# Own rows of the edges completed in place in the second stage of a four-layer graph network on one core

**Profiler page.** How to read it: one execution, slowest core, us unless ns; L and a number is a source line. 1 busy time by engine, 2 the same in 40 slices (tenths; PEclk the granted TensorE clock), 3 DMA queues, 4 the chain that set the end, 5 groups by cost and what they waited for, 6 DMA issues and landing times. The chain is left out here.

```text
span 2955.0 us, 46915 instructions
## 1 busy us (share of the span) xinstructions
PE 2300.4 (78%) x12335; PEld 1635.0 (55%) x12335; DVE 2169.9 (73%) x8340; ACT 1820.2 (62%) x3724; POOL 2156.6 (73%) x1745
## 2 busy tenths in 40 slices
PE   3999999999999999777852554554788888587784
PEld 2767766766666666666651444442465656444442
DVE  3777777777777778666642666657899999778886
ACT  2887887877777776444431665553588888633331
POOL 5999999889999995667765555548766775357775
PEclk9999999999999999889975777777999999888786
DMA  3433322222222211344444555534555555301110
GB/s 70 100 103 111 113 86 81 80 63 60 59 63 64 64 50 40 45 48 47 50 46 101 169 170 164 174 113 129 161 168 186 196 192 178 111 25 34 36 37 25
DMA packets 289694, 281.66 MB, mean 95 GB/s; under 512 B 52607, under 2 KB 201455, under 8 KB 289450
## 3 DMA queue, kind: packets, MB, share of 16 engines
q1 hardware_dynamic: 233049, 227.61, 25.5%
q0 software_dynamic: 56400, 51.26, 9.8%
HBM read 137.89 MB, written 142.34 MB: 95 GB/s over the span
## 5 line engine op out<-in xcount | busy, mean ns | idle before, releaser
L610 POOL TENSOR_TENSOR rn<-chv,mhalf 128x8 f32<-128x8 f32 (+3 forms) x429 | 757.8, 1781 | 342.8 <-DVE chv L1523 143.5
L871 PE MATMUL pm<-Wf,gT 128*128 128x128 f32 x3936 | 484.7, 283 | 76.1 <-ACT gT L1045 76.1
L871 PEld LDWEIGHTS pm<-Wf,gT 128*128 128x128 f32 x3936 | 471.6, 198 | 92.8 <-ACT gT L1045 79.9
L1049 ACT ACTIVATE oB<-ub,ynm 128x128 f32<-128x128 f32 x492 | 227.4, 489 | 145.6 <-DMA table_y<-oB 145.6
L839 PE MATMUL pm3a<-w_n,Wf 128*128 128x512 f32 x492 | 264.5, 619 | 21.4 <-ACT gT L1045 21.1
L839 PE MATMUL pm3b<-w_n,Wf 128*128 128x512 f32 x492 | 251.2, 592 | 0.0
L804 PE MATMUL pT<-ident,w_xh 128*128 128x128 f32 x1032 | 172.5, 293 | 59.9 <-DVE w_xh L1391 20.3
L1128 ACT ACTIVATE w_n<-pT,cols 128x512 f32<-128x512 f32 x123 | 95.5, 777 | 190.7 <-PE pT L804 190.7
L804 PEld LDWEIGHTS pT<-ident,w_xh 128*128 128x128 f32 x1032 | 127.0, 149 | 136.8 <-issue 64.3
L1045 ACT ACTIVATE gT<-pm3a,bf1c 128x512 f32<-128x512 f32 x246 | 166.9, 678 | 30.5 <-PE pm3a L839 30.5
L1385 DVE SCALAR_TENSOR_TENSOR rn<-chs,rn 128x4 f32<-128x4 f32 x127 | 22.3, 176 | 206.7 <-POOL rn L610 206.7
(11 more groups left out here) (313 smaller groups left out, 6417.6 us busy)
## 6 DMA issues: line engine op xcount, KB each, us to landing
table_y<-oB SPq DMA_DIRECT2D x97, 256.0 KB, 2.0
xin<-in_x_dram SPq DMA_DIRECT2D x66, 256.0 KB, 2.8
table_c<-oA SPq DMA_DIRECT2D x65, 256.0 KB, 2.1
out_dram<-s2b SPq DMA_DIRECT2D x65, 256.0 KB, 2.0
xin<-table_y SPq DMA_DIRECT2D x34, 256.0 KB, 4.2
xin<-table_b SPq DMA_DIRECT2D x34, 256.0 KB, 2.8
table_b<-s2b SPq DMA_DIRECT2D x33, 256.0 KB
w_hraw<-in_x_dram SPq DMA_DIRECT2D x32, 256.0 KB, 2.7
```

The source lines that it names most:

```text
L610: return POOL.tensor_tensor(out, in_, mhalf[:, 0:in_.shape[-1]], ALU.pow)
L871: mm = pe.matmul(pm4[:, r * D:(r + 1) * D], gT[:, c, r * P:(r + 1) * P], Wf2[:, c, :], start=(c == 0 and r == 0), stop=(c == 3), skip_grou ...
L1049: return A.activation(oB[:, ou % 2, r, :], ub[:, ou % 2, r, :], ACT.Identity, scale=ynm[:, (s - 1) % 2, 0, r:r + 1], bias=ynm[:, (s - 1) % ...
```

**Starting point.**

| what | before |
|---|---|
| median of 3 runs | 2956.51 us (2947.04 to 2959.2) |
| the profiled execution, its span | 2956.7 us, 2955.0 us |
| busy PE, DVE, ACT, POOL (whole span) | 78%, 73%, 62%, 73% |
| accumulating transfers of `q.add` (x25), start of first and last | 1170.0 us, 1569.8 us |
| accumulating scatters of `q.put` (x100), start of first and last | 1183.2 us, 1580.9 us |
| stage 2: first load of node rows, last store to `table_b` | 1584.6 us, 1971.9 us |
| stage 3: first load of node rows from `table_b` | 2069.5 us |
| busy in 1300 to 1400 us (edge steps): PE, DVE, ACT, POOL | 78.92, 64.62, 46.31, 69.03 us |
| busy in 1500 to 1600 us (end of stage 1): PE, DVE, ACT, POOL | 30.66, 30.09, 18.21, 58.81 us |
| busy in 1800 to 1900 us (beats): PE, DVE, ACT, POOL | 55.46, 65.54, 59.13, 56.83 us |
| data moved in 1300 to 1400 us, in 1800 to 1900 us | 49 GB/s (DMA share 0.42), 180 GB/s (0.61) |
| granted clock of PE in the same two stretches | 0.90, 0.76 |

**Task.**

```python
edge_index = jnp.stack([src, dst])
x = _layernorm(x + _L0_gnn_ref(x, edge_index, edge_attr_128, ...))   # GIN with an FFN, messages relu(xn[src] + attr)
x = _layernorm(x + _L1_gnn_ref(edge_index, x, 50000, L1_gnn_eps))    # (1 + eps) * X, plus a segment_sum over X[col]
x = _layernorm(x + _L2_gnn_ref(x, edge_index, ...))                  # GIN with a batch norm over all nodes
x = _layernorm(x + _L3_gnn_ref(x, edge_index, ...))                  # attention over the edges, segment softmax

def _L1_gnn_ref(edge_index, X, num_nodes, eps):
    row, col = edge_index[0], edge_index[1]
    neigh = jax.ops.segment_sum(X[col], row, num_segments=num_nodes)
    return (1.0 + eps) * X + neigh
```

**Modification.** In stage 1 the edge groups no longer write `oB` and no longer add it to Y with an accumulating transfer; the edge part of Y stays zero until the scatters of `q.put`, which are as before, less the wait for that addition. In stage 2, the first seven beats each take four own groups (the seventh takes one): the sums are loaded from Y, DVE computes `X * (2 + eps) + sums` in place in `X`, and SP stores the result to Y. The gathers from Y wait for all 25 of these stores. The edge groups enter at beats 8 + 5j/3 (8 to 48) instead of 2j (0 to 48); own rows are taken from `X`. Node rows are loaded into a ring of 5 pairs of buffers instead of 3, loads are issued five pairs ahead, and gathers have a ring of 3 instead of 2, issued ahead of the inverse root of the same beat.

```diff
@@ -51,6 +51,10 @@
 SPARE = N + EP
 BEATS = NG // 2
 BEATS_ALL = BEATS + 4
+E_BEATS = [8 + 5 * j // 3 for j in range(EG)]
+E_AT = {t: j for j, t in enumerate(E_BEATS)}
+OWN = 4
+IN_RING = 5
 LN3, LN1, LNE, LN2 = (slice(4 * k, 4 * k + 4) for k in range(4))
 
 
...
@@ -77,8 +81,9 @@
         self.rows = stage(0, BEATS)
         self.norm = stage(1, BEATS)
         self.gram = stage(2, BEATS)
-        self.width = 16 if t % 2 == 0 else 8
-        self.edge = lambda lag: (t - lag) // 2 if (t - lag) % 2 == 0 and 0 <= (t - lag) // 2 < EG else None
+        self.width = 16 if t in E_AT else 8
+        self.edge = lambda lag: E_AT.get(t - lag)
+        self.own = range(OWN * t, min(OWN * t + OWN, EG))
 
 
 class Step2:
...
@@ -240,9 +245,11 @@
         same4 = [f(t) for t in (xin[:, 0], xin[:, 1], gr[:, 0], gr[:, 1])]
         sums2 = [w["h"][:], w["xh1"][:]]
         open_i = f(w["msg"][:]).bitcast(I32)[:, 0:NG * R].rearrange("p (g r) -> p g r", g=NG)
-        rows_in = [[t[:, 0], t[:, 1]] for t in (xin, at, oA)]
+        fed = gT[:].rearrange("p c (r d) -> p c r d", r=R)
+        rows_in = [[t[:, 0], t[:, 1]] for t in (xin, at, oA, fed[:, 0:2], fed[:, 2:4])]
         rows_out = [[t[:].rearrange("p (b r d) -> p b r d", b=2, r=R)[:, b] for b in range(2)] for t in wide.values()]
-        own_in = [w["xb"][:], w["xc"][:]]
+        own_in = [w[n][:] for n in ("xb", "xc", "x1", "xh2")]
+        gr3 = [gr[:, 0], gr[:, 1], w["hraw"][:]]
         srcn, sum2 = [w["h"][:], w["xh1"][:]], [w["f0"][:], w["f1"][:]]
         gt2, h_junk = [w["n2"][:], w["r"][:]], f(w["xhs"][:])
 
...
@@ -407,9 +414,10 @@
 
         l1 = Steps("l1_", "same count far dup away mul idx", "sum", "rows")
         l1_added, l1_keys = pair("l1_added"), pair("l1_keys")
-        b_loaded, b_stored = [[sem("b_%s%d" % (n, k)) for k in range(3)] for n in ("loaded", "stored")]
-        o_loaded, e_got, base_added = pair("o_loaded"), pair("e_got"), sem("base_added")
-        b_st, b_var, b_pow, b_nm, b_rm = sem("b_st"), sem("b_var"), sem("b_pow"), sem("b_nm"), sem("b_rm")
+        b_loaded, b_stored = ([sem("b_%s%d" % (n, k)) for k in range(c)] for n, c in (("loaded", IN_RING), ("stored", 3)))
+        o_loaded, o_stored, own_sum = pair("o_loaded"), sem("o_stored"), sem("own_sum")
+        e_got = [sem("e_got%d" % k) for k in range(3)]
+        b_st, b_var, b_pow, factor = sem("b_st"), sem("b_var"), sem("b_pow"), Steps("b_", "nm rm")
         b_norm, b_gram, own_st, own_norm = sem("b_norm"), sem("b_gram"), sem("own_st"), sem("own_norm")
         e_st, e_norm, e_ts, e_td = sem("e_st"), sem("e_norm"), sem("e_ts"), sem("e_td")
         mid, wide_ones = Steps("mid_", "scan g gt", "mm", "h square"), sem("wide_ones")
...
@@ -523,11 +530,12 @@
                 for c in range(2):
                     g = 2 * p + c
                     row = LAST if g == NG - 1 else g * G
-                    sp.dma_start(rows_in[p % 3][c], rows4(Y[row:row + G, :])).then_inc(b_loaded[p % 3], 16)
-
-            def own_load(j):
-                ge(sp, own_norm, j - 1)
-                sp.dma_start(own_in[j % 2], edge4(Y[N + j * G:N + j * G + G, :])).then_inc(o_loaded[j % 2], 16)
+                    sp.dma_start(rows_in[p % IN_RING][c], rows4(Y[row:row + G, :])).then_inc(b_loaded[p % IN_RING], 16)
+
+            def own_load(t):
+                for j in Beat(t).own:
+                    ge(sp, own_sum, j - OWN + 1)
+                    sp.dma_start(own_in[j % OWN], edge4(Y[N + j * G:N + j * G + G, :])).then_inc(o_loaded[t % 2], 16)
 
             def beat(q):
                 if q.norm is not None:
...
@@ -535,15 +543,16 @@
                     sp.wait_ge(b_norm, p + 1)
                     for c in range(2):
                         store_rows(sp, xB, Group(p, c, "N"), rows_out[p % 3][c][:, :, 0:D]).then_inc(b_stored[p % 3], 16)
-                if q.t + 2 < BEATS:
-                    rows_load(q.t + 2)
-                j = q.edge(-2)
-                if j is not None:
-                    own_load(j)
+                    if p + IN_RING < BEATS:
+                        rows_load(p + IN_RING)
+                for j in q.own:
+                    sp.wait_ge(own_sum, j + 1)
+                    sp.dma_start(edge4(Y[N + j * G:N + j * G + G, :]), X[:, j * R:j * R + R, :]).then_inc(o_stored, 16)
+                own_load(q.t + 1)
 
             own_load(0)
-            rows_load(0)
-            rows_load(1)
+            for p in range(IN_RING):
+                rows_load(p)
             for t in range(BEATS_ALL):
                 beat(Beat(t))
 
...
@@ -695,41 +704,34 @@
                         for b in range(2):
                             pool.wait_ge(y_stored[b], Y_N[b])
 
-                    pool.wait_ge(base_added, 16 * (k + 1))
                     ge(pool, l1_added[1 - k % 2], 16 * R * ((k + 1) // 2))
                     for r in range(R):
                         POOL.indirect_dma_start(Y, bass.IndirectOffsetOnAxis(ap=sums_at[:, k % 2, r:r + 1], axis=0),
                                                 sums2[k % 2][:, r, :], None, bounds_check=SPARE + G - 1,
                                                 compute_op=ALU.add).then_inc(l1_added[k % 2], 16)
 
-                if q.add is not None:
-                    k = q.add
-                    j = EG - 1 - k
-                    pool.wait_ge(y_made, NG + k + 1)
-                    pool.wait_ge(y_zero, 16 * (EG + 1))
-                    ge(pool, l1_added[(k - 1) % 2], 16 * R * ((k + 1) // 2))
-                    POOL.dma_start(edge4(Y[N + j * G:N + j * G + G, :]), oB[:, k % 2], accum_op=ALU.add).then_inc(base_added, 16)
-
             for s in range(STEPS + 2):
                 step(Step(s))
 
             def beat(q):
                 t = q.t
-                if t < BEATS:
-                    pool.wait_ge(b_var, 5 * (t + 1))
-                    ge(pool, b_rm, t - 1)
-                    ge(pool, own_norm, min(t // 2, EG))
-                    ge(pool, e_norm, min(t // 2, EG))
-                    inverse_root(rn[:, t % 2, 0, 0:q.width], vv[:, 0:q.width]).then_inc(b_pow, 1)
                 for lag, tiles in ((-2, (0, 1)), (-1, (2, 3))):
                     j = q.edge(lag)
                     if j is not None:
                         row_gather(j, tiles)
+                if t < BEATS:
+                    normed = len([b for b in E_BEATS if b <= t - 2])
+                    pool.wait_ge(b_var, 5 * (t + 1))
+                    ge(pool, factor["rm"], factor.at("rm", t - 1))
+                    ge(pool, own_norm, normed)
+                    ge(pool, e_norm, normed)
+                    inverse_root(rn[:, t % 2, 0, 0:q.width], vv[:, 0:q.width]).then_inc(b_pow, 1)
 
             def row_gather(j, tiles):
-                ge(pool, e_norm, j - 1)
+                pool.wait_ge(o_stored, 16 * EG)
+                ge(pool, e_norm, j - 2)
                 for r in tiles:
-                    gather(gr[:, j % 2, r, :], Y, news_i[:, j * R + r:j * R + r + 1], e_got[j % 2])
+                    gather(gr3[j % 3][:, r, :], Y, news_i[:, j * R + r:j * R + r + 1], e_got[j % 3])
 
             pool.wait_ge(news_got, 16 * ET)
             pool.wait_ge(xA_made, EG)
...
@@ -738,7 +740,6 @@
                 pool.wait_ge(l1_added[b], ADDED[b])
             pool.wait_ge(l1["sum"], EG)
             pool.wait_ge(l1["count"], l1.at("count", EG))
-            row_gather(0, range(R))
             for t in range(BEATS_ALL):
                 beat(Beat(t))
 
...
@@ -1087,16 +1088,12 @@
                     act.wait_ge(te_done, u + 1)
                     ge(act, ma_made, u)
                     A.activation(f(w["ms"][:]), pG[:], ACT.Identity, bias=col["b1"], scale=col["g1"]).then_inc(ms_made, 1)
-                if ou is not None:
+                if ou is not None and ou < NG:
                     act.wait_ge(ynm_made, s)
-                    if ou < NG:
-                        ge(act, y_stored[ou % 2], 16 * (ou // 2))
-                    else:
-                        act.wait_ge(y_stored[ou % 2], Y_N[ou % 2])
-                        ge(act, base_added, 16 * (ou - NG - 1))
+                    ge(act, y_stored[ou % 2], 16 * (ou // 2))
                     y_rows([0])
                 gelu(2)
-                if ou is not None:
+                if ou is not None and ou < NG:
                     y_rows([1])
                 gelu(3)
                 if q.turn is not None:
...
@@ -1133,22 +1130,23 @@
             def beat(q):
                 if q.norm is not None:
                     p = q.norm
-                    act.wait_ge(b_rm, p + 1)
+                    act.wait_ge(factor["rm"], factor.at("rm", p + 1))
                     ge(act, b_gram, p - 2)
                     ge(act, b_stored[p % 3], 32 * (p // 3))
                     b = p % 2
                     for c in range(2):
                         for r in range(R):
                             i = R * c + r
```

(54 more changed lines are left out.)

**Predicted.** The prediction took a loop of transfers to pace stage 1's edge steps, and DVE's waits for gathers and loads to lengthen stage 2. 2956 us less 78, 20 and 16 gave 2842 us, range 2795 to 2890 us.

**After the run.** The kernel now needs 4.5% less time.

| | before | after |
|---|---|---|
| median | 2953.46 us (4 runs, 2947.04 to 2959.2) | 2819.82 us (4 runs, 2818.1 to 2822.37) |
| ratio to before | | 0.9549, 95% interval 0.9526 to 0.9572 |
| profiled execution, its span | 2956.7 us, 2955.0 us | 2819.83 us, 2818.1 us |
| stage 1, to the first load of own rows (`w_xb`) | 1584.2 us | 1491.6 us |
| stage 2, from there to the last store to `table_b` | 387.7 us | 340.5 us |

The kernel became 4.5% faster. Of the 136.9 us between the two spans, stage 1 gave 92.6 us and stage 2 gave 47.2 us; behind them 2.9 us were lost.

A forecast was written before the change was run, and what follows sets the result against it.

The forecast's parts named there:

- the first term: Edge steps of stage 1: 21 steps get shorter without the addition and its wait, saving about 78 us.
- the second: Last steps of stage 1, almost only two transfers: from about 16 us to 10 us, some 20 us more.
- The step: One edge step of stage 1: from 16.3 us to 12.8 us.
- The seven own beats: First seven beats of stage 2, loading and storing 25 own groups: 17 or 10 us each, about 90 us.
- The 42 others: Later beats of stage 2: from 7.9 us to 6.7 us each with deeper rings, 281 us.
- strongest way to a slower kernel: Stage 2: own beats take 25 us each, edge beats stay at 7.9 us, adding 120 us; 2980 us; slower 0.03.

The follow-up runs named there:

- the addition unchained: The kernel before, with the accumulating addition and its ScalarE writes kept but aimed at a zeroed scratch table, so addition and scatters need not await each other's landing: 2910.22 us.

**Why the prediction was right.**

It said 2842 us (2795 to 2890 us); 2819.82 us were measured, 22 us below. In stage 1 the mechanism held, and so did the size, in part because two terms missed in opposite directions. The term that was mis-sized is stage 2.

**Main cause in stage 1: waits on transfers.** The prediction held that the edge steps were paced by a loop (the four scatters land, the addition is issued and lands, ScalarE may write its buffer, PE gets its gelu), and not by any engine's work. That was right. With the two waits between addition and scatters removed, and the addition itself kept but aimed at a scratch table, the kernel fell from 2954.45 to 2910.22 us and stage 1 by 46.7 of the 92.6 us. The rest is put down to ScalarE's wait for the landing, by elimination: ScalarE's four writes without a transfer cost the changed kernel 3 us by the medians, an accumulating transfer of the same size with nobody waiting for it 1.5 us, both within the noise of 5 us, while in the kernel without the two waits ScalarE still waited 77.2 us in 280 us for the landing.

**The size of stage 1.** Forecast were 78 us in the steps and 20 us in the last ones, which hold little but transfers, 98 us; measured 92.6 us. Its own numbers give 73.5 us for 21 steps of 16.3 us, or 82 us at 16.7 us, and 78 us lies between. By the starts of the scatters, the first 19 of the 24 intervals between groups fell from 315 us (1183.2 to 1498.3 us) to 247 us (1184.0 to 1431.3 us), 68 us, and the last five from 77.0 to 51.5 us, 25 us: the first term was too large, the second too small. The step was put at 12.8 us from PE's busy time; it is 13.05 us and set by the loop of DVE and POOL's inverse roots (DVE 201.43 us busy and 37.9 us of waits for roots in 250 us). The reason was off, and that the number came out close is luck in this respect: PE, busy 220 us of the 250, needs nearly as much. For the last steps 10 us were forecast, and the very last took 9.7 us.

**Stage 2 was mis-sized.** Forecast were 371 us for 387 us; it took 340.5 us, 47.2 us less than before instead of 16 us. Two terms were too large. The seven own beats (the first seven of the 49, which complete the 25 own groups), put at 90 us, took 80 us, at 300 GB/s with a DMA share of 1.01; of the two rates that the forecast weighed, the faster one held. The 42 others, put at 6.7 us, took 6.2 us, 262 us for 281 us: DVE is busy 87% of them (64% of stage 2 before). The forecast's 6.7 us was not worked out from the waits that the rings remove: it had DVE's 54.6 us for gathers and "some more" for loads, and the loads were the larger part, 67.0 us in the same 360 us; after, gathers cost 18.8 us and node rows nothing.

**Main cause in stage 2: the rings, and not the in-place completion.** The deeper rings of node rows and gathers, with the gathers issued ahead of the inverse root, put alone on the kernel before, gave 68 us (2954.45 to 2886.41 us) and a stage 2 of 319.2 us. Completing the own rows in place, with the new schedule of the edge groups, then costs 21 us (340.5 us): the seven beats take 80 us where seven average beats of the kernel with the rings alone take 46 us (7 × 319.2 / 49), 34 us more, and the later ones, whose own rows lie in SBUF, give 12 us back (42 × 6.51 = 274 us, 262 us measured). In-place completion and schedule were not tried apart. Of the rings, that of node rows is worth 32 us on the changed kernel (2851.74 us with three pairs of buffers instead of five). Taking the third gather buffer away costs 58 us there (2878.06 us): DVE's waits for gathers grow from 18.8 to 48.5 us, and its waits for the inverse root from 14.0 to 44.6 us, because the gathers stand ahead of the root on POOL and the root waits with them.

So the 137 us between the two profiled executions are 93 us from the addition taken out of stage 1 with its waits and 68 us from the rings, less 21 us for completing the own rows in beats bound by transfers, less 3 us in the rest. The stage shares are read from one trace of each kernel and are sure to about 9 us: so much did the end of stage 1 differ between two kernels with the same code there (1584.2 and 1575.1 us). The forecast's strongest way to a slower kernel, own beats of 25 us each and later beats that stay at 7.9 us, did not come: they took 11 and 6.2 us.

**What to carry to other kernels.**

When no engine is busy over 80% and the period is long, write down the chain of issue, landing and buffer release around the transfers: here an accumulating transfer of 256 KB a step cost stage 1 some 90 us with its waits, and one of the same size from the same engine, into another table, nothing clear of noise (1.5 us) without them. Removing one of two waits in such a loop gives only part, since the other wait closes it again (44 us of the whole here). Before an operation is moved ahead of another in an in-order engine, count its buffers: where it has to wait for one, its wait is passed on to all that stands behind it, here some 30 us of waiting for the inverse root.

**What the runs showed of the hardware.**

- **A saturated DMA stretch.** From 1500 to 1560 us, with loads and stores in packets of mostly under 2 KB, the 16 engines' share was 1.01 at 300 GB/s, and in five own beats DVE was idle until the fourth own load had landed, 27.8 us together. The Trainium skill ("DMA: Bandwidth & Descriptors", "Specifications") gives about 358 GB/s as HBM's limit for one core, half of the 716 GB/s of a stack that two cores share. The mean here stays below it with the engines' time full, but slices of 1.6 us reached 396 and 403 GB/s with this one core at work (1499.9 to 1503.1 us, ahead of the first stores), so the trace does not show the figure as what bound it.
- **An accumulating transfer is slow to land, not dear to issue.** The direct one held POOL for 1.37 us at the median on `table_y` and for 1.95 us on the scratch table, while the write that waited for its landing came 5.1 us after its issue before (1363.35 to 1368.42 us) and 5.7 us with the addition unchained. The Trainium skill (the same page, "Rules for kernel authors") says that an accumulating transfer reads its destination and writes it later, so that another writer of the same bytes has to wait for its semaphore. That is the wait of the kernel before; no run here tried without it on the same bytes.
- **PE's clock followed the removed waits.** In the edge steps the granted clock went from 0.90 to 1.00 while PE's busy time rose from 79 to 90 us in 100. With the two waits removed and the addition kept, the clock stayed at 0.90 with PE busy 85 us in 100. One step of the timeline before shows both levels: 16 matmuls took 1.95 us at a granted clock of 1.00 (1363.3 to 1365.2 us), 2.4 GHz, and 3.58 us behind an idle stretch of 4.3 us, at 0.55 (1369.6 to 1373.1 us), nearly all of it at 1.2 GHz:

```profile
1363.30 1.95 PE L871 MATMUL pm<-Wf,gT 128*128 128x128 f32 x16
1369.54 3.58 PE L871 MATMUL pm<-Wf,gT 128*128 128x128 f32 x16 [4.30 <-ACT gT L1045]
```

By the Trainium skill ("TensorE: Matmul & The Clock Gate", "What's actually happening") an idle array gets half of its clock pulses until it has been busy again; the trace agrees (3.58 against 1.95 us). So a wait cost PE twice, once as idle time and once in the matmuls behind it. How much of the longer step is due to the slower matmuls was not measured apart.
